# Router columns beside the gate columns of one block, and one ScalarE function for all units

### What does this kernel compute?

```python
def _route(x, router_w, router_b, corr_bias):
    logits = x.astype(jnp.float32) @ router_w.T + router_b
    scores = jax.nn.sigmoid(logits)
    sfc = scores + corr_bias[None, :]
    # the 2 best of 4 groups (by the sum of a group's 2 best), then the 4 best of 16 experts
    ...
    w = jnp.take_along_axis(scores, idx, axis=1)
    w = w / (w.sum(-1, keepdims=True) + 1e-20)
    return (idx, w * SCALE)

def _forward(x3, ...):
    idx, w = _route(x, router_w, router_b, corr_bias)
    c = (jax.nn.one_hot(idx, E, dtype=w.dtype) * w[..., None]).sum(1)
    h = jax.nn.silu(jnp.einsum('th,ehi->tei', x, gWg) + gbg) * (jnp.einsum('th,ehi->tei', x, gWu) + gbu)
    out_e = jnp.einsum('tei,eih->teh', h, gWd) + gbd
    moe_out = jnp.einsum('te,teh->th', c, out_e)
    hs = jax.nn.silu(x @ sWg + sbg) * (x @ sWu + sbu)
    shared = hs @ sWd + sbd
    return (moe_out + shared).reshape(orig_shape)

h = _L0_tok_ref(x, ...)                       # patches, positions, class token
h = h + _L0_attn_ref(_layernorm(h), ...)
h = h + _L0_ffn_ref(_layernorm(h), ...)
```

### What does the change do?

The router's 16 weight columns are laid beside the 64 gate columns of block 1, whose gate product then has 80 output rows: 64 of the gate and 16 of the router. This block comes first of the early ones. Its weights, the first chunk, arrive in four transfers, and the router's columns leave the attention's weights. All units use Silu; `gated` and the sigmoid go; the router's sigmoid is written as 0.5 + 0.5 tanh(x/2), Tanh on ScalarE with half the bias, the rest in VectorE's copies of the scores. The turns of tiles 8 and 9 move from before the units of steps 3 and 4 to before and amid that of step 4.

```diff
-UNITS = [(m, j) for j in range(2) for m in range(EARLY)] + ...
+FIRST_BLOCKS = [SHARED_MB - 1] + [m for m in range(EARLY) if m != SHARED_MB - 1]
+UNITS = [(m, j) for j in range(2) for m in FIRST_BLOCKS] + ...
-XW_SPLITS = [(D, 2 * D + EXPERTS), (0, D)]
+XW_SPLITS = [(D, 2 * D), (0, D)]
...
+ROUTER_BLOCK = SHARED_MB - 1
+HALF = rows_of(ROUTER_BLOCK)
+GATE_AND_ROUTER = HALF + EXPERTS
+def gate_columns(m):
+    return (0, rows_of(m)) if m != ROUTER_BLOCK else (0, GATE_AND_ROUTER)
+def up_columns(m):
+    return (2 * rows_of(m), rows_of(m)) if m != ROUTER_BLOCK else (2 * GATE_AND_ROUTER, HALF)
+def all_columns(m):
+    at, n = up_columns(m)
+    return at + 2 * n
...
+            def load_first_chunk():
+                at = 512 * ROUTER_BLOCK
+                up_at, up_n = up_columns(ROUTER_BLOCK)
+                sides = moe_raw[:, 0, at:at + 2 * GATE_AND_ROUTER].rearrange("p (i e) -> p i e", i=2)
+                sp.dma_start(sides[:, :, 0:HALF],
+                             moe_w[:, at:at + 2 * HALF].rearrange("p (i e) -> p i e", i=2)).then_inc(s_moe_in[0], 16)
+                sp.dma_start(sides[:, :, HALF:GATE_AND_ROUTER], x_w[:, :, 3 * D:XW]).then_inc(s_moe_in[0], 16)
+                sp.dma_start(moe_raw[:, 0, at + up_at:at + up_at + 2 * up_n],
+                             moe_w[:, at + 2 * HALF:at + 4 * HALF]).then_inc(s_moe_in[0], 16)
+                sp.dma_start(moe_raw[:, 0, 0:at], moe_w[:, 0:at]).then_inc(s_moe_in[0], 16)
...
-            def router(j):
-                ...
-                product(ps[0:EXPERTS, 7 if j == 0 else 4, 0:n], *x_weights(3 * D, XW),
-                        lambda i: xT[:, i, a:a + n]).then_inc(s_logits, 1)
...
+                if u >= 2 and UNITS[u - 2][0] == ROUTER_BLOCK:
+                    pe.wait_ge(s_scoresT, UNITS[u - 2][1] + 1)
...
                 if step == 2:
-                    router(0)
                     turn(7)
-                if step == 3:
+                if step == 4:
                     turn(8)
-                if step == 4:
-                    turn(9)
-                if step == 5:
-                    router(1)
                 if step == 6:
                     turn_scores()
                 if step < NU:
                     gate(step)
+                    if step == 4:
+                        turn(9)
                     up(step)
...
-                act.activation(scoresT[:, a:a + n], ps[0:EXPERTS, 7 if j == 0 else 4, 0:n], ACT.Sigmoid,
-                               bias=col("router_b")[0:EXPERTS, :]).then_inc(s_scoresT, 1)
+                act.activation(scoresT[:, a:a + n], ps[HALF:GATE_AND_ROUTER, gate_bank(u), 0:n], ACT.Tanh,
+                               bias=half_b[HALF:GATE_AND_ROUTER, :], scale=0.5).then_inc(s_scoresT, 1)
...
-            act.activation(sig_g[:, 0, 0:1], idle[:, 0:1], ACT.Sigmoid)
+            act.activation(table[:, :], idle[:, 0:1], ACT.Silu)
...
-            sigmoid(0)
-            sigmoid(1)
+            silu(0)
+            scores_of(0)
+            silu(1)
             take_xT(7)
             high_of(8)
-            sigmoid(2)
-            scores_of(0)
+            silu(2)
             high_of(9)
-            take_xT(8)
             for step in range(STEPS):
-                if 3 <= step < SILU_FROM:
-                    sigmoid(step)
-                if SILU_FROM <= step < NU:
+                if step < NU and UNITS[step] == (ROUTER_BLOCK, 1):
+                    scores_of(1)
+                if 3 <= step < NU:
                     silu(step)
...
                 if step == 3:
+                    take_xT(8)
+                if step == 4:
                     take_xT(9)
-                if step == 4:
-                    scores_of(1)
...
-                dve.tensor_copy(scores[:, 0:full, :],
-                                ps[:, 5, 0:EXPERTS * full].rearrange("p (t e) -> p t e", e=EXPERTS)).then_inc(s_scores, 1)
+                dve.tensor_scalar(scores[:, 0:full, :], ps[:, 5, 0:EXPERTS * full].rearrange("p (t e) -> p t e", e=EXPERTS),
+                                  0.5, 0.5, ALU.mult, ALU.add).then_inc(s_scores, 1)
...
             norm(attended, new=NT + 3, old=NT + 2)
-            gated(0)
             norm(attended, new=NT + 4, old=NT + 3)
             times_up(0)
-            gated(1)
             norm(attended, old=NT + 4)
...
-                if 2 <= step < SILU_FROM:
-                    gated(step)
```

More of the change, by code:

```diff
@@ L49 @@
 EARLY = 5
-UNITS = [(m, j) for j in range(2) for m in range(EARLY)] + [(m, j) for m in range(EARLY, MB) for j in range(2)]
+FIRST_BLOCKS = [SHARED_MB - 1] + [m for m in range(EARLY) if m != SHARED_MB - 1]
+UNITS = [(m, j) for j in range(2) for m in FIRST_BLOCKS] + [(m, j) for m in range(EARLY, MB) for j in range(2)]
 NU = len(UNITS)
@@ L53 @@
 XW = 3 * D + EXPERTS
-XW_COLUMNS = [(D, D + MAIN, TAIL), (D + TAIL, D, MAIN), (2 * D, 2 * D, D + EXPERTS), (0, 0, D)]
-XW_SPLITS = [(D, 2 * D + EXPERTS), (0, D)]
+XW_COLUMNS = [(D, D + MAIN, TAIL), (D + TAIL, D, MAIN), (2 * D, 2 * D, D), (0, 0, D)]
+XW_SPLITS = [(D, 2 * D), (0, D)]
 C_ROW = 64
@@ L144 @@
 WEIGH_AT += [[]] * (STEPS - len(WEIGH_AT))
-SILU_FROM = 5
 WARMING = 9
 MOE_SLOTS = 8
-T_SLOTS, S_SLOTS, BLOCK_SLOTS, UP_SLOTS = 18, 2, 4, len(DEFERRED)
+T_SLOTS, BLOCK_SLOTS, UP_SLOTS = 18, 4, len(DEFERRED)
 ROUTED_MB = MB - SHARED_MB
@@ L218, in tower @@
         attn = sb("attn", [128, 2, T])
-        scoresT = h_tok[0:EXPERTS, :, :].rearrange("p t d -> p (t d)")[:, 0:T]
+        scoresT = h_tok[HALF:GATE_AND_ROUTER, :, :].rearrange("p t d -> p (t d)")[:, 0:T]
         scores = sb("scores", [128, NT, EXPERTS])
@@ L240, in tower @@
         c_slots += [v_tok[:, :, :, :].rearrange("p s i d -> p (s i d)")[:, 0:T]]
-        sig_g = sb("sig_g", [128, S_SLOTS, PART_MAX])
+        half_b = sb("half_b", [128, 1])
+        table = sb("table", [128, 1])
         up_b = sb("up_b", [128, UP_SLOTS, PART_MAX])
@@ L307, in tower @@
         s_h2 = sem("s_h2")
-        s_logits, s_scoresT, s_scores_ps, s_scores = sem("s_logits"), sem("s_scoresT"), sem("s_scores_ps"), sem("s_scores")
+        s_scoresT, s_scores_ps, s_scores = sem("s_scoresT"), sem("s_scores_ps"), sem("s_scores")
         s_beaten, s_masked = sem("s_beaten"), sem("s_masked")
@@ L312, in tower @@
         s_silu = sem("s_silu")
-        s_sig, s_gated, s_prod, s_hid = sem("s_sig"), sem("s_gated"), sem("s_prod"), sem("s_hid")
+        s_prod, s_hid = sem("s_prod"), sem("s_hid")
+        s_half_b = sem("s_half_b")
         s_down_hi, s_down_lo = sem("s_down_hi"), sem("s_down_lo")
@@ L321, in tower @@
         s_dve, s_pool = sem("s_dve"), sem("s_pool")
[L323 to L327, removed]
         def wait_kv_tok(engine, g):
@@ L391, in _ @@
                 a = 512 * CHUNK * c
-                sp.dma_start(moe_raw[:, c % RAW_SLOTS, :], moe_w[:, a:a + 512 * CHUNK]).then_inc(s_moe_in[c % RAW_SLOTS], 16)
+                if c == 0:
+                    load_first_chunk()
+                else:
+                    sp.dma_start(moe_raw[:, c % RAW_SLOTS, :], moe_w[:, a:a + 512 * CHUNK]).then_inc(s_moe_in[c % RAW_SLOTS], 16)
                 if c == RAW_SLOTS - 1:
@@ L564, in project @@
                 last.then_inc(s_proj, 1)
-            def router(j):
-                a, n = PARTS[j]
-                pe.wait_ge(s_xT, NT + 2 if j == 0 else 2 * NT)
-                pe.wait_ge(s_attn_taken, 4)
-                product(ps[0:EXPERTS, 7 if j == 0 else 4, 0:n], *x_weights(3 * D, XW),
-                        lambda i: xT[:, i, a:a + n]).then_inc(s_logits, 1)
             def turn_scores():
@@ L578, in turn_scores, with hidden @@
                     last = pe.transpose(ps[0:n, 5, EXPERTS * t:EXPERTS * (t + 1)], scoresT[:, a:a + n],
-                                        ident[0:EXPERTS, 0:EXPERTS])
+                                        ident[HALF:GATE_AND_ROUTER, HALF:GATE_AND_ROUTER])
                 last.then_inc(s_scores_ps, 1)
-            def hidden(u, at, o, done):
+            def hidden(u, columns, o, done):
                 m, j = UNITS[u]
                 a, n = PARTS[j]
-                r = rows_of(m)
-                at *= r
+                at, r = columns(m)
                 hi, lo = moe_hi[:, m % MOE_SLOTS, :], moe_lo[:, m % MOE_SLOTS, :]
@@ L608, in gate @@
                 elif u >= 2:
-                    wait_gated(pe, u - 2)
-                hidden(u, 0, gate_ps(u), s_gate)
+                    pe.wait_ge(s_silu, u - 1)
+                hidden(u, gate_columns, ps[0:gate_columns(m)[1], gate_bank(u), 0:PARTS[j][1]], s_gate)
             def up_taken(u):
@@ L620, in up @@
                 if u >= ROUTE_AT:
-                    wait_gated(pe, u - 1)
+                    pe.wait_ge(s_silu, u)
                 elif u >= 2:
                     up_taken(u - 2)
-                hidden(u, 2, up_ps(u), s_up)
+                hidden(u, up_columns, up_ps(u), s_up)
             def turn_combine():
@@ L754, in split_moe @@
                 c = m // CHUNK
-                w = 4 * rows_of(m)
```

(26 more changed lines are left out.)

### What did one profiled run look like?

One profiled execution on the slowest core, in us unless ns is written; L12 is line 12 of the kernel. 1 busy time (PEld: TensorE's weight loads), 2 busy tenths in 40 slices (PEclk: granted clock), 3 DMA queues, 4 the chain that ended last, 5 costly groups with the idle time before them and its releaser, 6 DMA issues.

```text
span 110.5 us, 2164 instructions
## 1 busy us (share of the span) xinstructions
PE 104.8 (95%) x709; PEld 95.5 (86%) x709; DVE 75.8 (69%) x238; ACT 54.8 (50%) x127; POOL 34.5 (31%) x70
## 2 busy tenths in 40 slices
PE   6899999999999999989999999999999999999970
PEld 2379979889977977978899999999999999999960
DVE  0047999868707679696382699779998888837650
ACT  0050544994497043466877786548646464413000
POOL 6002697539759856344246200000000000000000
PEclk9999999999999999999999999999999999999998
DMA  2999489970060660000006001878992000000023
GB/s 49 381 397 367 137 253 403 354 297 5 3 193 0 188 194 3 0 0 0 6 0 190 3 0 19 232 236 255 256 273 72 0 0 0 0 0 6 0 71 96
DMA packets 7373, 13.64 MB, mean 123 GB/s; under 512 B 1425, under 2 KB 4146, under 8 KB 7234
## 3 DMA queue, kind: packets, MB, share of 16 engines
q1 hardware_dynamic: 5410, 11.52, 33.4%
q10 hardware_dynamic: 1952, 1.98, 5.4%
HBM read 13.01 MB, written 0.49 MB: 122 GB/s over the span
## 4 chain that ended last, share of the span: by engine, by line
PE 65%; DVE 7%; POOL 7%; DMA 7%; ACT 4%; ACTq 4%; issue 2%; DVEq 0%
PE ps L432 40%; PE ps L660 8%; PE ps L665 7%; DMA xw_raw<-in_x_w 7%; POOL moe_lo L945 4%; PE ps L662 4%; ACTq L344 3%; PE ps L477 2%; PE ps L526 2%; POOL xw_lo L945 1%; ACT v_tok L784 1%; ACTq L353 1%; DVE h_tok L1130 1%; DVE stats L1079 1%; PE ps L528 1%
## 5 line engine op out<-in xcount | busy, mean ns | idle before, releaser
L432 PE MATMUL ps<-xT,moe_hi 128*128 128x256 f32 (+3 forms) x168 | 39.8, 305 | 0.3 <-DVE hid L1231 0.2
L432 PE MATMUL ps<-xT,moe_lo 128*128 128x256 f32 (+3 forms) x112 | 32.5, 298 | 0.0
L432 PEld LDWEIGHTS ps<-xT,moe_hi 128*128 128x128 f32 (+1 forms) x168 | 28.2, 184 | 1.3 <-issue 0.4
L811 ACT ACTIVATE wide<-ps,small_sb 128x336 f32<-128x336 f32 (+2 forms) x23 | 11.8, 515 | 18.1 <-PE ps L432 17.9
L432 PEld LDWEIGHTS ps<-xT,moe_lo 128*128 128x128 f32 (+1 forms) x112 | 20.7, 185 | 0.1
L1231 DVE SCALAR_TENSOR_TENSOR wide<-ps,small_sb,wide 128x256 f32<-128x256 f32 (+1 forms) x18 | 9.3, 518 | 5.9 <-PE ps L432 5.5
L660 PE MATMUL ps<-down_sides,hid_hi 128*128 128x384 f32 (+1 forms) x45 | 13.2, 353 | 0.0
L662 PE MATMUL ps<-down_sides,hid_lo 128*128 128x192 f32 (+1 forms) x45 | 11.3, 251 | 0.0
L945 POOL TENSOR_TENSOR moe_lo<-moe_raw,moe_hi 128x512 fp32r<-128x512 f32 (+1 forms) x8 | 9.5, 1205 | 5.5 <-ACT moe_hi L761 5.5
L457 PE MATMUL ps<-patch_sb 128*128 128x192 f32 (+1 forms) x60 | 10.6, 331 | 0.5 <-DMA patch_sb<-in_patches 0.4
L457 PEld LDWEIGHTS ps<-patch_sb 128*128 128x128 f32 (+1 forms) x60 | 9.4, 182 | 1.7 <-DMA patch_sb<-in_patch_w 0.9
(11 more groups left out here) (115 smaller groups left out, 184.7 us busy)
## 6 DMA issues: line engine op xcount, KB each, us to landing
moe_raw<-in_moe_w SPq DMA_DIRECT2D x7, 512.0 KB, 4.3
patch_sb<-in_down_w SPq DMA_DIRECT2D x1, 1344.0 KB, 6.9
patch_sb<-in_patches ACTq DMA_DIRECT2D x5, 192.0 KB, 5.6
patch_sb<-in_patch_w SPq DMA_DIRECT2D x2, 288.0 KB, 4.1
patch_sb<-c_dram SPq DMA_DIRECT2D x2, 222.0 KB, 3.3
xw_hi<-c_dram SPq DMA_DIRECT2D x2, 222.0 KB, 4.9
small_sb<-in_small SPq DMA_DIRECT2D x1, 422.5 KB, 3.4
patch_sb<-in_patches ACTq DMA_DIRECT2D x1, 384.0 KB, 7.6
```

The source lines that it names most:

```text
L432: last = pe.matmul(o, a, b, start=(i == 0), stop=(i == len(terms) - 1))
L811: act.activation(prod[0:r, u % T_SLOTS, 0:n], gate_ps(u), ACT.Silu, bias=col("gate_b")[0:r, m:m + 1]).then_inc(s_silu, 1)
```

### How long did it take before?

| | us |
|---|---|
| median of 3 runs (112.27 to 113.39) | 112.34 |
| the profiled execution, its own time | 112.28 |
| its span | 110.5 |
| TensorE matmul busy | 104.8 (95%) |
| VectorE busy | 75.8 (69%) |
| ScalarE busy | 54.8 (50%) |
| GpSimd busy | 34.5 (31%) |

### What happened to the run time?

Faster: a run takes 1.4% less time than it did.

The changed kernel takes 0.986 of the time before (95% interval 0.983 to 0.989): 1.56 us less, or 110.8 us against 112.34. The forecast was 111.2, in a range from 110.3 to 112.3. The ratio compares those runs of each kernel that lie within 1.5% of its fastest; over all 20 runs of each the medians are 112.67 and 111.77 us.

The account below looks back on a forecast made before the run. The prediction took TensorE to bound the kernel behind the attention, from 42 us on. Its terms: 112.34 - 1.55 (products and unit 0's wait) + 0.4 (later loads) = 111.2 us, range 110.3 to 112.3.

Parts of the forecast that it names:

- The router's ten products leave TensorE's stream: Behind the attention, on TensorE: five products of 0.59 us and five of 0.77 us go, 1.35 us less.
- The wait for VectorE's product of unit 0: TensorE's 0.39 us wait in the early units goes: 0.4 us won, half lost again as VectorE's queue holds the next unit.
- The table load on ScalarE counts nothing: The 1.28 us table load leaves ScalarE; TensorE ran on beneath it, so no gain is counted.
- the rival of more loads: If Silu and Tanh share no table: four more ScalarE loads, 3.5 us on the path, near 114.7 us; chance of slower 0.08.
- The first chunk's extra transfers delay the attention: Four transfers instead of one: blocks and output weights land 0.9 us later, 0.4 us of it on the path.

### Why the time came close to the forecast, and what the forecast missed

The main cause of the gain is TensorE's shorter stream; a second one, which was not foreseen, lies at the very end. From the first gate product to the turn of the scores the kernel took 9.20 us instead of 10.93, and from VectorE's last additions to the end 3.24 us instead of 3.96; it gave back 0.84 us ahead of the units. Together -1.73 - 0.72 + 0.84 + 0.08 = -1.53 us between the two profiles, and 1.56 us by the timing. With ten products like the router's put back into the changed kernel 1.2 us of this were lost again.

- **The router's ten products leave TensorE's stream: right.** The forecast took 0.59 + 0.77 = 1.35 us. In the trace before the second five run from 52.01 to 52.77, 0.76 us. Ten like products put back into the changed kernel made it 1.2 us slower and the stretch 1.07 us longer; the rest hid in a wait for the turned tokens.
- **The wait for VectorE's product of unit 0: right that it goes, wrong about what comes in its place.** The forecast counted 0.2 us net for a wait of 0.39 us that half comes back at the next unit. The 0.39 us are those of the weight load; the matmuls there started 0.46 us apart instead of 0.12, so 0.35 us were lost. No wait for a product followed, but one of 0.49 us did, elsewhere: the first unit of the second part waits for ScalarE to take the last turned tile. The forecast has no term for the moved turns; the two breaks of some 0.27 and 0.22 us ahead of the turns of tiles 8 and 9 are gone in the changed kernel as well. In all the stretch shrank 1.73 us, 0.38 more than the products. With Silu for all units alone it shrank 0.34, so some 0.3 us are left for the order of units and turns, an inference, as no run changed the order by itself.
- **The table load on ScalarE counts nothing: right, and the rival of more loads didn't come.** Before, ScalarE loaded tables at 6.64 and at 53.52 us, 1.28 us each; the changed kernel shows the one at 6.72 alone, though Tanh and Silu alternate after it. So they share a table here. The Trainium skill, "ScalarE: Activation LUTs", section "What ACT_TABLE_LOAD costs", gives about 1283 ns for a load, and the trace agrees with 1.28 us.
- **The first chunk's extra transfers delay the attention: right in kind, about right in size.** The forecast had the output weights 0.9 us later and 0.4 us of that on the path. VectorE's first multiplication by `blocks`, which waits for them, started 0.95 us later and TensorE's second outer product 0.63 us later, 0.26 of it as an open wait. With the router's columns laid out by the host, so that the chunk came in one transfer, the product started 0.55 us earlier and the kernel took 0.5 us less. By the first gate product the changed kernel was 0.84 us late; of that 0.13 us also stand in the kernel with Silu alone, which has none of the new loads.
- **The step that failed is what the forecast left out: the end of the kernel.** Its sum has no term for what lies behind the units, so all of that was to move along unchanged. But taking five multiplications and their waits from VectorE left its program ten instructions shorter, and with that one fetch of instructions, a packet of 8 KB, disappeared, which before fell into the transfer of the last output: five of the output's 80 rows started only when the packet had ended. That output landed in 2.5 and 2.7 us in two profiles before and in 1.8 us in all of the changed kernel. With VectorE's program brought back to its old length by ten idle memsets at the start, the landing was 2.8 us and the kernel 0.8 us slower; with twelve the fetch came earlier, before VectorE's last operation, and cost nothing. So of the 0.9 us that Silu for all units brought by itself, only 0.34 lay in the units.

The misses partly cancel, so the nearness of the total is in part luck: the end's 0.7 us and 0.2 us of waits came on top of the forecast gain of 1.15 us, and the rows show 0.4 us more lost ahead of the units than forecast.

The Trainium skill, "Runtime: NRT & Kernel Launch", section "Instruction fetch mechanics", says that an engine's sequencer fetches its next block of instructions by a DMA queue of its own while it runs the present one, and that crossing a block is mostly hidden. The fetch that came ahead of VectorE's last operation agrees (1.8 us to landing); the one behind the last issue does not: with it the kernel took 0.8 us more. The Trainium skill, "DMA: Bandwidth & Descriptors", section "Queues, rings and completion order", says that the write to a semaphore lands only after all earlier writes of that DMA engine, across its queues. The traces agree as far as they go: where the fetch fell into the output, the semaphore's last step came behind the five late rows, 0.68 us after the fifteenth in the kernel before and 1.0 us after it with the ten memsets. The record names no DMA engine; that the fetch and the late rows shared one is inferred from the rows starting as the packet ended.

### What carries over to other kernels?

In a stretch where one engine's stream is full, columns laid beside a product that runs anyway cost nothing here (matmuls 0.12 us apart with 80 weight columns as with 64), and what leaves the stream leaves the time, but for what hid in a wait: 1.35 us of products, 1.1 to 1.2 us of time. A small rearrangement of a load is paid for by whatever queues behind it: three more transfers cost 0.5 us although nobody waited for the chunk itself; let the host lay the data out. When a change gains more than its stretch shows, compare the last landing, and when the last transfer of instructions starts, before crediting the idea; the count alone does not tell, as a fifth transfer that started ahead of VectorE's last operation cost nothing.

### What was not expected of the hardware?

The length of an engine's program, in idle instructions at its very start, moves the end of the kernel: with 310 VectorE instructions the last 60 KB landed in 1.8 us, with 320 in 2.5 to 2.8, with 322 in 1.8 again. The granted clock of TensorE fell to 0.50 for some 3 us around 41 us in some profiles of both kernels and not in others. Its mean was below 0.99 in 10 of 24 timed executions of the changed kernel and in 16 of 45 of the kernel before. In the changed kernel's first 20 the ten with the lower mean took 112.4 us in the median, the other ten 111.1. Why was not tried.
